# A decoder kernel with its items in a written-out order and GpSimd's product cut into four instructions

**Profiler page.** One profiled execution on the slowest core, in us unless ns is written; L12 is line 12 of the kernel. 1 busy time (PEld: TensorE's weight loads), 2 busy tenths in 40 slices (PEclk: granted clock), 3 DMA queues, 4 the chain that ended last, 5 costly groups with the idle time before them and its releaser, 6 DMA issues.

```text
span 1835.0 us, 25733 instructions
## 1 busy us (share of the span) xinstructions
PE 1396.8 (76%) x9530; PEld 663.7 (36%) x9530; DVE 1115.1 (61%) x2336; ACT 707.1 (39%) x1012; POOL 360.2 (20%) x427
## 2 busy tenths in 40 slices
PE   3678878755545675785668989888799799977886
PEld 1333323321322331442234535334344344444443
DVE  3677747786686578579866546654225424257745
ACT  0245556632423123112524452445525335433342
POOL 3224540023114105204421030111301200020000
PEclk7669988865766886896788989999899899988897
DMA  7702132000100310512031141120301501041111
GB/s 165 179 9 54 37 71 36 1 2 1 35 1 13 65 28 1 124 31 53 3 72 35 36 96 53 59 68 2 92 2 35 104 24 59 1 90 33 36 41 33
DMA packets 50072, 86.35 MB, mean 47 GB/s; under 512 B 13718, under 2 KB 42198, under 8 KB 45526
## 3 DMA queue, kind: packets, MB, share of 16 engines
q1 hardware_dynamic: 49950, 84.71, 20.0%
HBM read 66.95 MB, written 15.60 MB: 45 GB/s over the span
## 4 chain that ended last, share of the span: by engine, by line
PE 51%; DVE 23%; ACT 8%; DMA 6%; issue 6%; SPq 5%; POOL 2%; ACTq 0%; POOLq 0%; DVEq 0%
PE ps L1032 6%; PE ps L1186 6%; PE ps L1152 5%; PE ps L959 4%; PE ps L1153 4%; DVE MX L1396 4%; PE ps L1159 3%; PE ps L870 3%; ACT WORK L1818 3%; PE ps L965 3%; SPq L2157 2%; DVE SIDE L1530 2%; PE ps L917 2%; DVE SIDE L1534 2%; PE ps L1081 2%
## 5 line engine op out<-in xcount | busy, mean ns | idle before, releaser
L1396 DVE TENSOR_REDUCE MX<-ps 128x3 f32<-128x462 f32 (+5 forms) x704 | 412.2, 628 | 217.3 <-PE ps L965 151.3
L1818 ACT ACTIVATE WORK<-ps 128x1024 f32<-128x1024 f32 (+1 forms) x352 | 312.3, 947 | 137.1 <-PE ps L993 92.2
L959 PE MATMUL ps<-KH,QH 48*128 48x154 bf16 (+5 forms) x1536 | 145.8, 279 | 129.9 <-DVE MX L1396 77.0
L1032 PE MATMUL ps<-WORK,VA 128*18 128x512 f32 (+3 forms) x1536 | 171.5, 542 | 4.1 <-ACT WORK L1818 3.5
L2068 POOL TENSOR_TENSOR SIDE<-SIDE 128x2048 f32<-128x2048 f32 x16 | 101.7, 6355 | 369.4 <-ACT SIDE L1887 328.1
L959 PEld LDWEIGHTS ps<-KH,QH 48*128 48x128 bf16 (+1 forms) x1536 | 61.2, 100 | 294.2 <-DVE MX L1396 153.7
L1912 ACT ACTIVATE SIDE<-ps 128x512 f32<-128x512 f32 x96 | 57.2, 597 | 273.9 <-PE ps L1153 273.7
L993 PE MATMUL ps<-QH,KH 54*128 54x512 bf16 (+3 forms) x768 | 122.2, 372 | 51.1 <-ACT WORK L1818 35.6
L2058 POOL TENSOR_SCALAR_AFFINE_SELECT WORK<-WORK 128x256 f32<-128x256 f32 (+1 forms) x192 | 95.1, 500 | 307.7 <-ACT WORK L1818 307.4
L1642 DVE TENSOR_TENSOR SIDE<-SIDE,ps 128x512 f32<-128x512 f32 x96 | 65.9, 688 | 120.7 <-ACT SIDE L1912 120.7
L1159 PE MATMUL ps<-SIDE 128*128 128x128 f32 x768 | 107.3, 285 | 36.6 <-DVE SIDE L1653 19.7
(11 more groups left out here) (279 smaller groups left out, 2208.0 us busy)
## 6 DMA issues: line engine op xcount, KB each, us to landing
SIDE<-in_experts SPq DMA_DIRECT2D x96, 192.0 KB, 2.4
scratch<-HQ SPq DMA_DIRECT2D x48, 192.0 KB, 2.9
QH<-scratch SPq DMA_DIRECT2D x48, 192.0 KB
SIDE<-in_wide SPq DMA_DIRECT2D x8, 1024.0 KB, 6.1
QH<-scratch SPq DMA_DIRECT2D x48, 128.0 KB
scratch<-HK SPq DMA_DIRECT2D x16, 192.0 KB, 2.9
QH<-scratch SPq DMA_DIRECT2D x48, 64.0 KB
KH<-scratch SPq DMA_DIRECT2D x16, 192.0 KB
```

What stands on the lines that cost most here:

```text
L959: mms[b] = pe.matmul(banks[b][:, c * pitch:c * pitch + width], qr[b][:, h, t * 128:t * 128 + 128], kr[b][:, h, 0:width], start=(c == 0), s ...
L1032: mm = pe.matmul(ps[32 * j:32 * j + 2 * NV, UB, q0:S], lhsT.rearrange("p a c -> p (a c)"), PB[:, (PAIR_BASE[F] + where[pi]) % NSLOT, b, at ...
L1396: dve.tensor_reduce(MX[:, 32 * b + i0:32 * b + i0 + cnt], src, AX.X, ALU.max, negate=True).then_inc(freed, 1)
L1818: act.activation(PB[:, N % NSLOT, :, lo:hi], wide_banks("pair", F, n)[:, :, lo:hi], ACT.Exp).then_inc(sem("exp_done"), 1)
```

**Starting point.**

| what | before |
|---|---|
| time, median of 3 executions | 1827.16 us (1827.08 to 1831.81) |
| the profiled execution: time, span | 1836.74 us, 1835.0 us |
| TensorE matmul (PE) | 1396.8 us busy, 76% |
| VectorE (DVE) | 1115.1 us, 61% |
| ScalarE (ACT) | 707.1 us, 39% |
| GpSimd (POOL) | 360.2 us, 20% |
| mean granted TensorE clock | 0.85 of full speed |
| the chain that ended last, share of the span | PE 51%, DVE 23%, ACT 8%, DMA 6%, issue 6% |

**Task.**

```python
x = _layernorm(x + _L0_attn_ref(x, ...))    # causal, 16 heads of 8, rotary with scales     (L0a)
x = _layernorm(x + _L0_xattn_ref(x, ctx))   # attention over 154 context rows               (L0x)
x = _layernorm(x + _L0_ffn_ref(x, ...))     # quantised, depthwise convolution, silu        (ffn0)
x = _layernorm(x + _L1_attn_ref(x, ...))    # attention of each token over its own heads    (heads1)
x = _layernorm(x + _L1_xattn_ref(x, ctx))   # (L1x)
x = _layernorm(x + _L1_ffn_ref(x, ...))     # 16 experts, top 2, with a capacity            (moe1)
x = _layernorm(x + _L2_attn_ref(x, ...))    # causal, rotary                                (L2a)
x = _layernorm(x + _L2_xattn_ref(ctx, x))   # (L2x)
x = _layernorm(x + _L2_ffn_ref(x, ...))     # gated, then two hidden products with gelu     (ffn2)
x = _layernorm(x + _L3_attn_ref(x, ...))    # one head, shared projection                   (self3)
x = _layernorm(x + _L3_xattn_ref(x, ctx))   # (L3x)
x = _layernorm(x + _L3_ffn_ref(x, ...))     # 8 experts, all of them for every token        (moe3)

def _L1_attn_ref(x, Wqkv, Wproj, bproj):    # the block whose product the change cuts
    ...
    scores = jnp.einsum('bnhd,bngd->bnhg', q, k) / SCALE
    attn = jax.nn.softmax(scores, axis=-1)
    out = jnp.einsum('bnhg,bngd->bnhd', attn, v)
    ...
```

**Modification.** All items stand in a written-out list in place of the list scheduler's. `FRONT_ORDER`, `SIDE_ORDER` and `TAIL_ORDER` give the sequence of the attention stages, of the others and of the tails (`wo`, `square`, `mean`, `x`); `STEPS` names one kind after another, and each name takes the next item of that kind from those sequences. `hv` is issued as four GpSimd instructions of four heads each; the waits on its semaphore count in fours, so each reader still waits for a whole product. The expressions of the other items stay as they are, and so do the buffers.

```diff
+PIECES = 4
...
-            add("h0t", q, [("silu0", FC - 1)], [("h0t", q - 1)] if q else [])
+            add("h0t", q, [("silu0", FC - 1)], ([("h0t", q - 1)] if q else []) + ([("h0b", q - 2)] if q >= 2 else []))
...
-def plan():
...
-FRONTS_KEYS, ITEMS = plan()
+FRONT_ORDER = """
+L0a.0 L0a.1 L0a.2 L0a.3 L0x.0 L0x.1 L0x.2 L0x.3 L1x.0 L1x.1 L2a.0 L1x.2 L2a.1 L1x.3 L2x.0 L2x.1 L2a.2 L2a.3 L2x.2 L2x.3
+L3x.0 L3x.1 L3x.2 L3x.3
+""".split()
+SIDE_ORDER = """
+ffn0.0 ffn0.1 heads1.0 ffn0.2 ffn0.3 heads1.1 moe1.0 heads1.2 moe1.1 heads1.3 moe1.2 moe1.3 ffn2.0 ffn2.1 self3.0
+self3.1 ffn2.2 ffn2.3 self3.2 self3.3 moe3.0 moe3.1 moe3.2 moe3.3
+""".split()
+TAIL_ORDER = """
+L0a.0 L0a.1 L0a.2 L0a.3 L0x.0 L0x.1 ffn0.0 L0x.2 ffn0.1 L0x.3 heads1.0 ffn0.2 ffn0.3 L1x.0 heads1.1 moe1.0 L1x.1
+heads1.2 moe1.1 heads1.3 L2a.0 L1x.2 L2a.1 moe1.2 L1x.3 L2x.0 moe1.3 L2x.1 L2a.2 ffn2.0 L2a.3 ffn2.1 self3.0 self3.1
+L2x.2 L2x.3 ffn2.2 L3x.0 ffn2.3 self3.2 self3.3 L3x.1 moe3.0 L3x.2 moe3.1 L3x.3 moe3.2 moe3.3
+""".split()
+STEPS = """
+project*5 base pieces project send project*4 max*5 pieces max*9 send max*8 split project*2 max turn max project max pair
+max project pair max pair max pair*2 max pair project value*3 pieces rest max pair*2 max pair max pair max value pair
+max pair*2 max value max pair send pair max value max value pair max value copy pair*2 max value max project max value
+max value pair max split pair project pair*2 max value turn pair max pair value max value*2 max pair*2 max value pair
+copy max pair out pair out project max value max pair*2 max pair project max value max mix project pieces max value max
...
+def keys(names):
+
+    return [(name.split(".")[0], int(name.split(".")[1])) for name in names]
+
+
+def ordered_items():
+
+    waiting = {kind: [(kind, ("setup", 0), 0)] for kind in ("base", "rest", "masks", "w0", "tables2")}
+    tail = ("wo", "square", "mean", "x")
+    for key in keys(FRONT_ORDER) + keys(SIDE_ORDER):
+        for kind, _, i in stage_items(*key):
+            if kind not in tail:
+                waiting.setdefault(kind, []).append((kind, key, i))
+    for kind in tail:
+        waiting[kind] = [(kind, key, 0) for key in keys(TAIL_ORDER)]
+    out = []
+    for step in STEPS:
+        kind, _, times = step.partition("*")
+        for _ in range(int(times or 1)):
+            out.append(waiting[kind].pop(0))
+            if kind == "max":
+                out.append((kind, out[-1][1], out[-1][2] + 1))
+    assert not any(waiting.values()), waiting
+    return out
+
+
+FRONTS_KEYS, ITEMS = keys(FRONT_ORDER), ordered_items()
 FRONTS = [(ATTENTION[stage], b) for stage, b in FRONTS_KEYS]
 PAIR_BASE, BLOCK_BASE, SELECT_BASE = [0], [0], [0]
 for _li, _b in FRONTS:
@@ -595,6 +454,12 @@
 
 def check_plan():
 
+    at = {item: n for n, item in enumerate(ITEMS)}
+    for stage in CHAIN:
+        for b in range(B):
+            for item, (data, order) in stage_items(stage, b).items():
+                for needed in data + order:
+                    assert at[needed] < at[item], (needed, item)
     where = {it: n for n, it in enumerate(PLAN)}
     assert TAILS == [key for kind, key, i in PLAN if kind == "x"]
     for n, key in enumerate(TAILS):
@@ -1530,7 +1395,7 @@
                     link(dve.tensor_tensor(p, qs.unsqueeze(2).broadcast_to([128, H, H, DH]),
                                            ks.unsqueeze(1).broadcast_to([128, H, H, DH]), ALU.mult))
                     if n >= 2:
-                        dve.wait_ge(sem("values1_weighted"), n - 1)
+                        dve.wait_ge(sem("values1_weighted"), PIECES * (n - 1))
                     link(dve.tensor_reduce(SC1[i], p, AX.X, ALU.add))
                     link(dve.tensor_reduce(MH1[i], SC1[i], AX.X, ALU.max))
                     dve.tensor_tensor(SC1[i], SC1[i], MH1[i].unsqueeze(2).broadcast_to([128, H, H]), ALU.subtract)\
@@ -1539,7 +1404,7 @@
                     dve.wait_ge(sem("exp1h_done"), n + 1)
                     link(dve.tensor_reduce(RH1[i], SC1[i], AX.X, ALU.add))
                     link(dve.reciprocal(RH1[i], RH1[i]))
-                    dve.wait_ge(sem("values1_weighted"), n + 1)
+                    dve.wait_ge(sem("values1_weighted"), PIECES * (n + 1))
                     link(dve.tensor_reduce(OH1[:, q], PV1.rearrange("p (h e g) -> p h e g", h=H, g=H), AX.X, ALU.add))
                     dve.tensor_tensor(OH1[:, q], OH1[:, q], RH1[i].unsqueeze(2).broadcast_to([128, H, DH]), ALU.mult)\
                         .then_inc(sem("heads1_mixed"), 1)
@@ -1879,7 +1744,7 @@
                     if q == 0:
                         side_free(act, key)
                     if q >= 2:
-                        act.wait_ge(sem("values1_weighted"), n - 1)
+                        act.wait_ge(sem("values1_weighted"), PIECES * (n - 1))
                     act.activation(QKV1[n % 2].rearrange("p w h e -> p (w h e)"), bank[:, 0:384], ACT.Copy).then_inc(freed, 1)
                 else:
                     act.wait_ge(sem("scores1_shifted"), n + 1)
@@ -2064,10 +1929,13 @@
                 pool.wait_ge(sem("exp1h_done"), n + 1)
                 if q:
                     pool.wait_ge(sem("heads1_mixed"), n)
-                v = QKV1[i][:, 2].rearrange("p g e -> p e g").unsqueeze(1).broadcast_to([128, H, DH, H])
-                pool.tensor_tensor(PV1.rearrange("p (h e g) -> p h e g", h=H, g=H),
-                                   SC1[i].unsqueeze(2).broadcast_to([128, H, DH, H]), v, ALU.mult)\
-                    .then_inc(sem("values1_weighted"), 1)
+                out = PV1.rearrange("p (h e g) -> p h e g", h=H, g=H)
+                v = QKV1[i][:, 2].rearrange("p g e -> p e g").unsqueeze(1)
+                n_heads = H // PIECES
+                for at in range(0, H, n_heads):
+                    hs = slice(at, at + n_heads)
+                    pool.tensor_tensor(out[:, hs], SC1[i][:, hs].unsqueeze(2).broadcast_to([128, n_heads, DH, H]),
+                                       v.broadcast_to([128, n_heads, DH, H]), ALU.mult).then_inc(sem("values1_weighted"), 1)
 
             for kind, key, i in PLAN:
                 if kind == "pieces":
```

More of the change, by code:

```diff
@@ L142 @@
 EXPERTS = {"moe1": NE, "moe3": NE3}
[L143 to L148, removed]
[3 rows of a table removed]
-          "pair": 4.7, "wide": -54.4}
@@ L153 @@
[L153 to L206, removed]
[6 rows of a table removed]
[L213 to L217, removed]
@@ new lines @@
+max value pair max split pair project pair*2 max value turn pair max pair value max value*2 max pair*2 max value pair
+copy max pair out pair out project max value max pair*2 max pair project max value max mix project pieces max value max
+pair*2 max wo pair max value square pair max value max mean pair max value*2 max value pair copy max pair send x pair
+max value max pair*2 value split out pair max pair turn pair*2 max value max value pair max pair value*2 max pair*2
+value max pair value copy max pair*2 max value max pair*2 max value max project*2 out pair max value max pair*2 max
@@ new lines @@
+value max pair*2 masks value project mix project pieces pair*2 max value pair max value*2 pair max wo copy pair max
+value send pair max pair value pair max pair value square max split pair*2 mean out x value turn value max pair project
+value max pair*2 max value*2 pair max pair project*3 copy pair max pair value pieces max out value max pair*2 value max
+pair mix pair max pair value*2 pair max value*2 pair max split pair wo send pair max value copy pair*2 max value max
+pair square pair turn value max pair value max pair mean pair max value pair max value pair max value*2 max x pair value
@@ new lines @@
+pair max copy project out project pair max out project*2 pair value*2 pieces pair mix pair value pair send w0 copy split
+wo turn out pair max value square pair max pair mean max value x max value project copy project out project*2 max mix
+pair max wo max pair*2 max value square max mean max pair x pair max value pieces split send pair q0x pair value copy
+pair*2 max q0t pair max h0 turn max h0 value*3 copy pair max silu0*3 out value silu0 out pair max h0t*2 mix pair h0b
+pair max h0t wo h0b h0t square mean h0b*2 pair max x wo pair*2 q0x square value max pair*2 value q0t pair copy max h0
@@ new lines @@
+mean h0 value out silu0 value*2 silu0 copy max out silu0*2 h0t mix h0t h0b h0t h0b h0t h0b wo x h0b square wo max split
+qkv mean qkv hs turn hv hs hm pair*2 qkv square value pair*2 hv value pair hs value hm qkv pair copy out pair mean
+pair*2 tables2 pair value*2 hv hs hm value copy out mix x wo square mean hv hm x ht q0x wo q0t x square h0 mean x h0
+project silu0*4 project*3 pieces send h0t*2 h0b h0t h0b h0t h0b*2 max wo max q0x square max q0t max h0*2 silu0 max
+silu0*3 max*2 h0t*2 h0b h0t h0b h0t h0b mean max*2 x h0b max wo max split qkv*2 turn pair hs hv pair square qkv mean
@@ new lines @@
+pair hs pair value pair*2 hm pair value hv pair value pair hs copy hm hv pair qkv hs value hm hv value*2 copy out*2 mix
```

(50 more changed lines are left out.)

166 lines of the change are left out of this document (removed), and 9 rows, old and new, of tables (URGENT, costs).

**Effect.** Change in run time: -4.2%.

| what | before | after |
|---|---|---|
| time, median | 1829.5 us | 1753.7 us |
| ratio, with its 95% interval | | 0.958 (0.954 to 0.962) |
| the profiled execution: span | 1835.0 us | 1756.2 us |
| TensorE busy | 1396.8 us | 1378.9 us |
| TensorE not busy (span less busy) | 438.2 us | 377.3 us |

The kernel became 75.8 us faster. The spans of the two traced executions differ by 78.8 us. Divided into TensorE's idle and busy time, that is 60.9 us less idle and 17.9 us less busy, for the same number of matmuls, 9530.

A forecast was written before the change was run, and what follows sets the result against it. No single engine was taken to bound the kernel: TensorE is busy three quarters of the span but idles behind others. From 1827 us, 11 us for the split and 13 us for the order gave 1803 us, between 1760 and 1840.

The forecast's parts named there:

- The split: GpSimd's product in heads1 cut in four: VectorE waits shorter, 13 us off subtracts, 4 us off multiplies, two thirds counted: 11 us.
- nothing overlaps sooner: GpSimd's product in heads1: VectorE still waits for all four pieces, so the cut brings no earlier overlap; no size given.
- more starts lengthen the product: GpSimd's product in heads1: four instructions instead of one make it slightly longer; no size given.
- The order: Written-out list: fills part of TensorE's 110 us of waits for maxima and keys; an eighth, 13 us, with larger uncertainty.
- It moves items by a few places: Written-out list: keeps the work and the coarse sequence of stages, shifting items only by a few places.
- The rival: Fixed order stalls in-order engines, the 110 us of waits grow by a third: 1853 us; slower by over 0.3%: chance 0.18.

**Why the direction was right and the size wrong.**

**What was measured, and its main cause.** The time went from 1829.5 to 1753.7 us. The order by itself, with the product in one instruction, took 70 us off (ratio 0.962, 0.958 to 0.966); the four pieces by themselves took 8 us off (0.9956, 0.9935 to 0.9976). The main cause is the order. With both changes TensorE was idle for 377.3 us instead of 438.2, and busy for 1378.9 us instead of 1396.8 with the same number of matmuls at a mean clock of 0.866 instead of 0.850: 60.9 and 17.9 us. The order's own share is mostly idle time: with the product in one instruction in both lists, 52.1 us less idle and 26.1 us less busy; with four pieces in both, 63.7 and 14.4 us. Single traces do not divide it more finely.

**The split: right.** The prediction read VectorE's 2.7 us subtracts as waits for GpSimd's running instruction and gave the cut 11 us: two thirds of 13 us off the subtracts and 4 us off the layer norm's multiplies. Measured were 8 us. In the old order the subtracts gave 11.8 us and the multiplies 10.5 us, and VectorE was busy for 19.1 us less, so a smaller share than two thirds reached the time; that the sum came out near has some luck in it. VectorE was indeed the busier engine where heads1 runs, 367.0 us of 503 us against TensorE's 311.7. The subtract's mean fell from 1753 to 1011 ns, and the last multiply's longest from 5787 to 1956 ns. With eight pieces the longest subtract was 617 ns while a piece took at least 821 ns, which rules out a wait for the whole product and fits one until the end of the piece that runs. The Trainium skill says this of the two engines' common port, in "SBUF — State Buffer", section "SBUF: two separate sides": it is an exclusive lock, held for the whole instruction, and a VectorE instruction with two SBUF inputs contends with a GpSimd one that reads SBUF. This trace agrees: the two-input subtract stretched from 0.43 to 2.7 us, while the reduction of 128x2048 elements, with one input, took 2.29 us each time, beside a running product too. It was also right that nothing overlaps sooner, as the last sum still waits for all pieces, and that more starts lengthen the product: its shortest time rose from 5.33 us to 5.85 us in four pieces and 6.57 us in eight.

**The order: the step that failed is its size.** The prediction took two of TensorE's waits, for maxima and for keys, 110 us together, as the pool and gave the order an eighth of it, put at 13 us (it is nearly 14). The order was worth 70 us. The pool was the wrong one: these two waits rose to 128.7 us. What fell are smaller waits that were left out, those for the exponentials (35.6 to 10.8 us), the experts' running sums (19.7 to 1.1), the split maxima (25.8 to 6.6) and the copies (22.0 to 11.3). All of TensorE's idle time was 438.2 us, and it fell by 14%; the same eighth of that would have given 55 us. The eighth itself had no ground in the rows. Nor is the time tied to the waits that fell here: with the first quarter in the old order and the rest in the new one the kernel took the same time, 1751.6 us, with 20.6 us for the exponentials and 18.2 us for the copies.

No row of before could show that the new list is the better one. Twelve lists made by moving items of one of the two were slower than it, so the right direction of this term was a bet on the list having been well chosen.

**The clock was left out.** The prediction counted idle time one for one and put a change of TensorE's busy time at nothing. In the last 30% of the matmuls TensorE's waits, all rows of that stretch added, fell from 73.2 to 46.4 us, the granted clock rose from 0.92 to 0.96, and its busy time fell from 457.6 to 436.8 us. Nearly half of that stretch's 47 us is busy time. In the stretch before it the clock fell from 0.92 to 0.90 and the busy time rose from 359.1 to 371.8 us. Time and clock go together between executions of one and the same list, too: with the order alone the fastest took 1754.2 us at 0.874 and the slowest 1770.5 us at 0.864. Over the whole kernel 60.9 us less idle time came with 17.9 us less busy time. No run sets the clock by itself, and that the busy time fell because of the shorter idle time is not shown. The kernels with moved items agree only broadly: one had 510.2 us idle and 1424.9 us busy at 0.838, the shaken ones over 800 us idle and over 1560 us busy, but another had 523.5 us idle and only 1397.9 us busy at 0.858.

**"It moves items by a few places": too small, and no reason for a small effect.** Counted in the two lists of 2338 items, an item stands 12.5 places apart on average. The sequence of stages, side users and tails is the same, as the prediction said. The runs show what such shifts can do. Moving the 24 transposes of the maxima in the old order 4 places later cost 57 us; moving them up to 5 places sooner in the new order cost 67 us; a random shift by 2.4 places made either list 35% slower.

**The rival, a fixed order that stalls the queues and takes 1853 us: did not come,** but its mechanism is real. All twelve lists made by moving items of one list were slower than the list they came from, by 11 us up to 630 us; in the new list with the random shift TensorE's wait for the maxima rose from 66.1 to 176.5 us. That a list is slow when it no longer fits the durations is inferred and not shown.

**What is shown and what stays open.** Shown is that the order is the main cause, and that one link of a chain answers to its distance in the list. With the transposes of the maxima (`turn`) 4 places later in the old order TensorE's wait for the split maxima fell from 26.0 to 14.8 us; up to 5 places sooner in the new order it rose from 6.6 to 30.0 us. With the shift of one link other waits grew: later transposes left the scores waiting for the loaded maxima (29.7 to 88.2 us), and when the stores and loads of the keys were moved sooner, the experts' weights in the same queue came later (6.7 to 43.2 us). None of the links and kinds that were moved carries the gain: even starting the maxima sooner, which shortened the wait for the split maxima to 7.2 us and left the one for the loaded maxima near its 30 us, ended 22 us slower than the unmoved list with four pieces. The gain lies in two stretches, from 25 to 40% of the matmuls (503 to 454 us) and in the last 30% (536 to 489 us), while the one between lost 17 us; the first quarter has no part in it, since the old order there and the new one afterwards took 1751.6 us. Why the new list is better is open beyond this: which few places would be enough was not found. Shifts also change which PSUM bank each item gets, as the banks are dealt out in the list's order; that this costs part of the time was not tried.

**What to carry to other kernels.**

Size a new order from all of the main engine's idle time, not from the longest waits alone, and widen the range accordingly: the links trade waits with one another, and the busy time may change with the idle time. Judge a list of in-order work as a whole on the chip; an edit that cures one wait, as four places for one kind did here, can cost several times the cure elsewhere. Cut a long GpSimd instruction that makes a two-input VectorE instruction wait, but stop where the consumer waits for the last piece: here eight were no better than four.

**What the runs showed that was not expected.**

- How sharp a list is. A random shift by 2.4 of 2338 places took TensorE's idle time from 377.3 to 814.5 us (span 2375.0 less 1560.5 busy), at a granted clock of 0.769.
- TensorE's busy time is no constant. The same 9530 matmuls took 1370 us to 1587 us in these kernels, the latter at a mean granted clock of 0.762 where the engine was idle most.
- Two-input VectorE instructions and GpSimd block each other both ways. Four pieces that began at 409.70 us, during a two-input VectorE instruction of 2.28 us, took 8.00 us together, and the longest single piece 3.54 us; the shortest took 1.46 us. The product in one piece took 5.3 to 7.4 us.
